# Softmax shifts brought beside the queries by eight transposes and one ScalarE copy, in place of one transpose, one VectorE copy and two transfers

**Profiler page.** One profiled execution on the slowest core, in us unless ns is written; L12 is line 12 of the kernel. 1 busy time (PEld: TensorE's weight loads), 2 busy tenths in 40 slices (PEclk: granted clock), 3 DMA queues, 4 the chain that ended last, 5 costly groups with the idle time before them and its releaser, 6 DMA issues.

```text
span 1973.6 us, 29136 instructions; the slowest of 8 cores (1934.6 to 1973.6 us)
## 1 busy us (share of the span) xinstructions
PE 1635.2 (83%) x8168; PEld 735.1 (37%) x8168; DVE 1177.4 (60%) x2038; ACT 744.6 (38%) x1383; POOL 607.7 (31%) x493
## 2 busy tenths in 40 slices
PE   3778887897899999865899999789999759999960
PEld 1332332332333333324344444344444324444430
DVE  5444665555666666546577666556666526656647
ACT  1244454454455655652232223222222212222325
POOL 3000000000000000100356566446545416556627
PEclk9887898888889999785899999899999979999995
DMA  9999999999999992673442954997584997822268
GB/s 185 140 124 120 126 127 133 136 143 141 137 135 134 136 133 73 230 160 123 102 83 42 293 87 100 321 314 135 158 217 76 272 321 148 285 48 36 30 203 341
DMA packets 98392, 308.12 MB, mean 156 GB/s; under 512 B 40832, under 2 KB 46976, under 8 KB 90432
## 3 DMA queue, kind: packets, MB, share of 16 engines
q0 software_dynamic: 78352, 242.63, 66.7%
q1 hardware_dynamic: 19888, 63.62, 9.8%
HBM read 951.88 MB, written 116.92 MB: 542 GB/s over the span
## 4 chain that ended last, share of the span: by engine, by line
PE 30%; DMA 14%; POOL 5%; issue 3%; DVE 1%; DVEq 1%; ACT 0%; POOLq 0%; SPq 0%; ACTq 0%
PE psU L1201 19%; DMA wupa<-wub,dni 10%; PE psY L1222 9%; DMA wupc<-wuc,sti 2%; POOL x1b L1144 1%; POOL wdn L1078 1%; PE psV L1211 1%; DMA wdn<-wdb,dni 1%; POOL wupc L1078 1%; PE psV L1181 1%; DMA b2bc<-b,b2i 1%; POOL xtm L1082 0%; POOL b1bc L1078 0%; POOL zt L1089 0%; DMA zin<-zt 0%
## 5 line engine op out<-in xcount | busy, mean ns | idle before, releaser
L523 DVE TENSOR_REDUCE mxv<-psS 128x1 f32<-128x512 f32 (+1 forms) x448 | 253.7, 574 | 243.0 <-PE psS L879 135.3
L1201 PE MATMUL psU<-wupa,xfm 128*128 128x512 bf16 x1248 | 302.7, 399 | 68.1 <-DMA wupa<-wub,dni 66.7
L1237 ACT ACTIVATE gt<-gt 128x512 f32<-128x512 f32 x156 | 98.3, 630 | 605.6 <-DVE gt L1458 605.6
L724 ACT ACTIVATE attnT<-psTT 128x512 bf16<-128x512 f32 x448 | 222.3, 505 | 264.3 <-PE psTT L905 137.5
L1222 PE MATMUL psY<-wdn,hf 128*128 128x512 bf16 x1248 | 296.5, 381 | 7.6 <-DMA wdn<-wdb,dni 5.6
L1201 PE MATMUL psU<-wupc,xfm 128*128 128x512 bf16 x1248 | 282.1, 379 | 0.0
L1458 DVE TENSOR_TENSOR gt<-psU,b1bc 128x512 f32<-128x512 f32 x156 | 107.8, 691 | 272.5 <-PE psU L1201 270.3
L452 POOL TENSOR_SCALAR xre<-xre,ost 128x1024 f32<-128x1024 f32 x12 | 34.2, 2846 | 631.0 <-ACT ost L765 631.0
L812 PE MATMUL psPP<-t1fm,wqk 128*128 128x512 bf16 x512 | 206.0, 426 | 26.2 <-DVE kaug L516 18.6
L1502 DVE COPY wupc<-wupc 128x8192 bf16 x76 | 174.6, 2298 | 60.9 <-DMA wupc<-wuc,sti 30.8
L902 PE MATMUL psTT<-qaug,kaug 128*128 128x512 bf16 x448 | 162.8, 363 | 54.0 <-ACT attnT L724 29.0
(11 more groups left out here) (280 smaller groups left out, 2074.6 us busy)
## 6 DMA issues: line engine op xcount, KB each, us to landing
wub<-wua POOLq DMA_DIRECT2D x8, 4096.0 KB, 379.7
wdb<-wdn POOLq DMA_DIRECT2D x8, 4096.0 KB, 422.6
xln<-x SPq DMA_DIRECT2D x18, 512.0 KB, 13.3
zt<-xln SPq DMA_DIRECT2D x16, 512.0 KB, 13.7
x1b<-x SPq DMA_DIRECT2D x16, 512.0 KB, 10.0
zin<-zt SPq DMA_DIRECT2D x16, 512.0 KB, 12.7
y<-x1b SPq DMA_DIRECT2D x16, 512.0 KB, 6.9
xre<-x SPq DMA_DIRECT2D x14, 512.0 KB, 20.3
```

The source lines that it names most:

```text
L523: e.tensor_reduce(mxv[:, m:m + 1], psS[:, b0:b0 + w], AX.X, OP.max).then_inc(mx_ok, 1)
L724: e.activation(attnT[:, (u % NA) * W + qs:(u % NA + 1) * W], psT[u % 2][:, qs:512], AF.Exp).then_inc(p_ok, 1)
L1201: mm = e.matmul(psU[n % 2][:, g * 512:(g + 1) * 512], xfm[b % 2][:, kc * B:(kc + 1) * B], w[:, w0 + kc * 1024 + g * 512:w0 + kc * 1024 + ( ...
```

**Timings so far.**

| | before |
|---|---|
| timed, median of 3 runs (lowest to highest) | 1965.77 us (1964.47 to 1969.83) |
| span of the profiled execution, slowest core | 1973.6 us |
| spans of the other cores in it | 1934.6 to 1960.7 us |
| TensorE matmul busy | 1635.2 us (83%) |
| VectorE busy | 1177.4 us (60%) |
| ScalarE busy | 744.6 us (38%) |
| from 60 to 830 us: TensorE, VectorE, ScalarE busy | 657.60, 451.85, 395.76 us |
| granted TensorE clock in that stretch | 0.88 |

**Reference program.**

```python
# per core: x is 2048 x 1024; 16 heads of 64; chunks of W = 512 tokens
def attn(x):                       # of layernorm(x)
    q, k, v = heads(x @ w_qkv)
    kcat = concat(k_prev_chunk, k_chunk)      # 1024 keys a chunk
    vcat = concat(v_prev_chunk, v_chunk)
    scores = q @ kcat.T / 8, masked causally
    return (softmax(scores) @ vcat) @ w_out
x = x + layernorm(attn(layernorm(x)))
# 8 experts, the best 2 per token, hidden size 2048
x = x + layernorm(rmsnorm_residual_moe(layernorm(x)))
```

**Patch.** The shifts are stored with the high and low part of one piece side by side, at columns 64 to 79 of a tile that is zero elsewhere. Eight transposes take windows of 128 columns that start two columns further each time, so that the two parts of each piece land in rows 64 and 65 of the PSUM bank, 128 columns per piece. ScalarE copies the two rows of 1,024 columns straight into rows 64 and 65 of the query tile. The small tile, VectorE's copy and the two transfers are gone, and the first "k" of a group waits for the copy instead of the transfers.

```diff
-    hl = sA("hl", [128, 16], BF16)
-    srow = [sA(f"srow{i}", [16, 128], BF16) for i in range(2)]
+    hl = sA("hl", [128, 144], BF16)
+    hlv = hl[:, 64:80].rearrange("p (b t) -> p t b", t=2)
...
     def sp_attn(e):
-            elif what == "shiftcopy":
-                g = a[0]
-                e.wait_ge(hlc_ok, g + 1)
-                if g >= NQ:
-                    e.wait_ge(k_mm, KCUM[g - NQ + 1])
-                for i in range(2):
-                    e.dma_start(out=qaug[64 + i:65 + i, (g % NQ) * 2 * W:(g % NQ + 1) * 2 * W].rearrange("p (r q) -> p r q", q=128),
-                                in_=srow[g % 2][8 * i:8 * i + 8, :]).then_inc(shr_in[g % 2], 16)
...
     def dve_attn(e):
+        e.memset(hl[:, :].bitcast(F32), 0.0)
...
-                e.tensor_scalar(hl[:, 0:8], m, -1.0, None, OP.mult)
+                e.tensor_scalar(hlv[:, 0, :], m, -1.0, None, OP.mult)
                 e.drain()
-                e.scalar_tensor_tensor(hl[:, 8:16], m, -1.0, hl[:, 0:8], OP.mult, OP.subtract).then_inc(hl_ok, 1)
-            elif what == "shiftcopy":
-                g = a[0]
-                e.wait_ge(hlT_mm, g + 1)
-                if g >= 2:
-                    e.wait_ge(shr_in[g % 2], 32 * (g // 2))
-                b0 = 1024 * TURN[g, "T"]
-                e.tensor_copy(srow[g % 2][:, :], psSb[0:16, b0:b0 + 128]).then_inc(hlc_ok, 1)
+                e.scalar_tensor_tensor(hlv[:, 1, :], m, -1.0, hlv[:, 0, :], OP.mult, OP.subtract).then_inc(hl_ok, 1)
...
     def act_attn(e):
+            elif what == "shiftcopy":
+                g = a[0]
+                e.wait_ge(hlT_mm, g + 1)
+                b0 = 1024 * TURN[g, "T"]
+                e.copy(qaug[64:66, (g % NQ) * 2 * W:(g % NQ + 1) * 2 * W], psSb[64:66, b0:b0 + 1024]).then_inc(hlc_ok, 1)
...
     def pe_attn(e):
-                e.transpose(psSb[0:16, b0:b0 + 128], hl[:, :], idb[:, :]).then_inc(hlT_mm, 1)
+                for b in range(8):
+                    tr = e.transpose(psSb[:, b0 + 128 * b:b0 + 128 * (b + 1)], hl[:, 2 * b:2 * b + 128], idb[:, :])
+                tr.then_inc(hlT_mm, 1)
...
                 if n == 0:
-                    e.wait_ge(shr_in[g % 2], 32 * (g // 2 + 1))
+                    e.wait_ge(hlc_ok, g + 1)
```

More of the change, by code:

```diff
@@ L260, in build_nc @@
     sc_mm, mx_ok, hl_ok, hlT_mm, hlc_ok = sem("sc_mm"), sem("mx_ok"), sem("hl_ok"), sem("hlT_mm"), sem("hlc_ok")
-    shr_in = [sem("shr0_in"), sem("shr1_in")]
     k_mm, p_ok, av_mm, rc_ok, ao_ok = sem("k_mm"), sem("p_ok"), sem("av_mm"), sem("rc_ok"), sem("ao_ok")
```

**Estimate beforehand.** Whatever holds TensorE's next instruction in its fixed order was taken to set the attention stage. Transposes 17 plus bank hold 33, minus transfer waits 24.5 and clock 8, gave about +17 us: 1983 us, range 1948 to 2018.

**After the run.** The edit cost 3.2% of the run time.

The change made the kernel slower: 2035.89 us against 1965.12, ratio 1.0325 (95% interval 1.0289 to 1.0361).

A forecast was written before the change was run, and what follows sets the result against it.

The forecast's parts named there:

- VectorE's copy: Attention stage: the copy leaving VectorE is 0.20 us a group; VectorE isn't full, so nothing was counted for it.
- The copy itself: ScalarE's copy of 1,024 elements, priced at 1.15 us from a row with the same row length.
- the hold on the bank: Score bank waits for ScalarE's copy behind the normaliser: TensorE stands 2.4 us a group, 66 us, 33 after taking half back.
- the give-back: TensorE's other waits in attention shrink while it stands, taking back half of 66 us; full give-back means 1950 us.
- The seven further transposes a group: Added on TensorE in attention: 7 x 32 transposes at 0.076 us each, 17 us.
- The two transfers a group: Removed in attention: TensorE's waits for them, 24.5 us in five places, plus another 8 us of slow clock.
- 8 us of clock: Slow TensorE matmuls after the five transfer waits in attention, 0.59 us against 0.38; 8 us saved by removing them.

**Why the prediction had the direction and missed the size.**

The main cause of the loss is the place, in ScalarE's fixed order, of the copy that brings the shifts out of the score bank. It stands behind an exponential and the two activations of the softmax normaliser, holds a score bank until it is done, and TensorE, which needs that bank next and takes its matmuls in order, waited for it 61.9 us in 29 places. With that copy alone moved directly behind the transposes, and nothing else changed, the kernel took 1937.87 and 1941.88 us, against 2026.91 to 2037.41 for the change and 1965.12 before.

Step by step (the forecast was 1983 us, +17):

- That the copy would be held up behind the normaliser and hold the bank was right, and its size too: 2.4 us were foreseen in a stretch, 66 us in all; one place of the trace shows 2.37 us, and the total is 61.9 us. The copy itself, priced at 1.15 us, took 1.00.
- That half of this would be given back, because the engines TensorE waits for catch up while it stands, is the step that failed. TensorE's other waits in attention stayed: 29.0 us on the exponentials before and after, 24.9 and 25.3 on the maxima, 17.2 and 14.8 on the keys. The engines it waits for did not catch up: ahead of the exponentials ScalarE waited 282.0 us for TensorE in the changed kernel and 189.4 with the copy moved forward, and VectorE ahead of the maxima 286.8 and 192.8. A reading that fits, though no run takes it apart, is that these waits end chains which start with TensorE's own matmuls: a score must be made before ScalarE or VectorE can read it, so a chain is as long after a stall as before. Work that is already under way is another matter: with only the small copy moved from VectorE to ScalarE, and the two transfers kept, the waits for the transfers fell from 24.5 to 13.0 us. So the hold on the bank, put at 33 us after the give-back, cost attention 84.9 us, the time won in it by moving the copy forward; this 52 us is as large as the whole miss of 53, and the errors of the other terms nearly cancel.
- The hold on the bank cost more than the waits. In the stretch read, TensorE's granted clock was 0.99 in the 1.8 us behind a stall of 2.37 us and then fell to 0.50, and its 512-column matmuls rose from 0.38 to 0.64 us. With the copy moved forward, the granted clock in attention is 0.90 instead of 0.85, TensorE's busy time 27 us less for the same instructions, and attention ends 84.9 us sooner in the mean of the cores. I had charged a lower clock to the waits that the change removes, 8 us, and none to the waits that it makes. The Trainium skill, page "TensorE: Matmul & The Clock Gate", section "HAM oscillation — how this bites in real kernels", describes a kernel whose waits between tiles put the matmuls that follow at half clock each time. The trace agrees in part: the granted clock is lower with the 29 stalls of 2.1 us in the mean than without them, but in the stretch read the first matmuls behind the stall still ran at the full clock.
- The seven further transposes a group were put at 17 us. With them alone added to the kernel before, attention ended 7.5 us later and the total did not differ measurably (ratio 1.0031, 0.9990 to 1.0072).
- The two transfers a group were put at 24.5 us and 8 us of clock. With the copy moved forward attention ends 30.2 us sooner than before (874.9 against 905.1), with the transposes in it; so leaving out the transfers and VectorE's copy is worth about 30.2 + 7.5 = 37.7 us, against 32.5: 28.5 are waits that are gone, 4.0 of them for VectorE's copy, which I had not counted. The 8 us of clock no run shows by itself; 9.2 us are left for it and for all else. That the transposes cost the same 7.5 us in both kernels is assumed here.

With the measured terms the attention stage comes to 7.5 + 84.9 - 37.7 = +54.7 us. As the 37.7 is worked out as the remainder, this is a split of the measured shift and no test of it. The time of the slowest core rose by 70.8 us, 16 more. The spans of the eight cores rose by 58.1 us in the mean (1953.5 to 2011.6 in the profiled executions), so some 3 of these 16 lie behind attention on the mean core. The other 13 lie in how far the slowest core ends behind the mean, which differs from one execution to the next: 14.3 to 24.1 us in three timed executions of the changed kernel, 8.1 to 27.4 in eleven of the kernel before, 21.2 and 20.1 in the two profiled ones. Whether the change adds to it is open.

That ScalarE takes its list strictly in order is stated by the Trainium skill, page "TensorE: Matmul & The Clock Gate", section "Architectural detail: the array is 16× 32×32, not 1× 128×128". The trace agrees: the copy's input was there at 556.34 us, ScalarE was idle until 557.57, and the copy still began at 559.50, after the three activations ahead of it.

**What to carry to other kernels.**

When a step moves to another engine, look up what stands ahead of it in that engine's order and who needs the buffer that it frees; the copy's place was worth more here than its whole length. Do not take back part of a new stall of the engine that feeds the others unless the traces show other work under way, such as a transfer, that the stall lets finish, and charge the slower clock behind a stall to the stalls that a change makes as well as to those that it removes.

**What the runs showed of the hardware.**

- Eight 128 x 128 transposes back to back took 0.61 us in the timeline, 0.08 us each, though a single record of such a transpose lasts 0.25 us in the mean of the 256.
- ScalarE's copy of 2 partitions x 1024 took 1.00 us, that of 16 x 128 0.25 us: here the time went with the row length, not with the number of elements (2,048 in both).
- With 29 stalls of 2.1 us in the mean the granted clock of the whole attention stage was 0.85, and 0.90 for the same TensorE instructions in the same order without them; it was 0.87 in the kernel before. What ended the fast clock in each single place was not tried.
